# One turn of fourteen pairs in place of two turns of seven in an attention loop

**Profiler page.** One profiled execution on the slowest core, in us unless ns is written; L12 is line 12 of the kernel. 1 busy time (PEld: TensorE's weight loads), 2 busy tenths in 40 slices (PEclk: granted clock), 3 DMA queues, 4 the chain that ended last, 5 costly groups with the idle time before them and its releaser, 6 DMA issues.

```text
span 3607.1 us, 64958 instructions
## 1 busy us (share of the span) xinstructions
PE 3389.4 (94%) x21016; PEld 2130.0 (59%) x21017; DVE 1864.9 (52%) x3576; ACT 1587.5 (44%) x3366; POOL 1433.9 (40%) x1336
## 2 busy tenths in 40 slices
PE   2699999999999999999999999999389999999998
PEld 1466767667676676766767667675254444444443
DVE  4756565665656656566565665655762222222222
ACT  2455555555555555555555555554002222222222
POOL 1334444344443433434344343433414444444444
PEclk9899999999999999999999999999679999999999
DMA  4010000100000000000000000000224565665431
GB/s 158 15 22 14 18 18 23 22 14 18 15 25 22 14 19 14 27 19 17 18 14 27 18 17 18 14 20 6 54 73 93 127 174 125 185 152 112 77 71 31
DMA packets 115772, 173.10 MB, mean 48 GB/s; under 512 B 18065, under 2 KB 66815, under 8 KB 115507
## 3 DMA queue, kind: packets, MB, share of 16 engines
q1 hardware_dynamic: 79203, 93.41, 9.3%
q0 software_dynamic: 30000, 63.66, 9.3%
q10 hardware_dynamic: 6304, 12.58, 1.0%
HBM read 129.61 MB, written 48.35 MB: 49 GB/s over the span
## 4 chain that ended last, share of the span: by engine, by line
PE 83%; DVE 6%; DMA 3%; issue 3%; ACT 2%; POOL 0%; DVEq 0%; SPq 0%; POOLq 0%; ACTq 0%
PE ps_k L1409 12%; PE ps_s L1610 11%; PE ps_a L1461 11%; PE ps_a L1353 11%; PE ps_w L1439 8%; PE ps_s L1453 8%; PE ps_a L1377 7%; PE ps_k L1632 3%; PE ps_w L1632 3%; PE ps_a L1476 3%; DMA out<-o_tile,scatter_now 2%; PE ps_a L1525 2%; PE ps_w L1579 2%; PE ps_s L1608 1%; DVE s_max L1093 1%
## 5 line engine op out<-in xcount | busy, mean ns | idle before, releaser
L664 POOL TENSOR_TENSOR probs<-probs,p_inv 100x722 f32<-100x722 f32 x256 | 354.9, 1390 | 725.6 <-DVE p_inv L1102 725.5
L1409 PE MATMUL ps_k<-wk_sb,ctxT 128*128 128x512 f16 x2304 | 603.5, 380 | 3.1 <-issue 2.1
L858 ACT ACTIVATE probs<-ps_s,s_bias,rq 100x361 f32<-100x361 f32 x512 | 332.6, 652 | 415.4 <-DVE s_bias L1095 415.4
L1610 PE MATMUL ps_s<-w_ring,xT_tile 128*128 x1056 | 491.0, 608 | 0.0
L1461 PE MATMUL ps_a<-pT,ctx 128*128 128x400 f16 (+1 forms) x2304 | 413.4, 333 | 9.3 <-DVE ctxT L1020 9.3
L1439 PE MATMUL ps_w<-wo_sb,oT 128*100 128x512 f16 x1536 | 378.0, 383 | 1.2 <-DVE oT L1112 1.2
L755 POOL DMA_INDIRECT out<-o_tile,scatter_now x132 | 211.1, 1599 | 407.8 <-issue 282.2
L1313 DVE TENSOR_SCALAR g_min<-ps_s 128x256 f32<-128x256 f32 x132 | 56.0, 425 | 590.4 <-PE ps_s L1610 590.4
L1453 PE MATMUL ps_s<-kT,qT 128*100 128x361 f32 x1024 | 357.1, 470 | 3.4 <-ACT probs L858 3.4
L1106 DVE SCALAR_TENSOR_TENSOR pT<-ps_a,pT 128x400 f16<-128x400 f32 (+1 forms) x384 | 207.6, 568 | 293.9 <-ACT pT L868 293.7
L674 POOL TENSOR_SCALAR k_se<-k_ss,epsk 128x12 f32<-128x12 f32 x128 | 41.1, 321 | 768.9 <-DVE k_ss L1136 654.8
(11 more groups left out here) (212 smaller groups left out, 5267.0 us busy)
## 6 DMA issues: line engine op xcount, KB each, us to landing
w_ring<-in_L_ffn_w_gate SPq DMA_DIRECT2D x32, 512.0 KB, 4.5
w_ring<-in_L_ffn_w_up SPq DMA_DIRECT2D x32, 512.0 KB, 5.5
w_ring<-in_L_ffn_w_down SPq DMA_DIRECT2D x32, 512.0 KB, 6.4
ctx_whole<-in_ctx SPq DMA_DIRECT2D x32, 256.0 KB, 2.8
x_in<-in_x SPq DMA_DIRECT2D x32, 200.0 KB
x1xn<-in_x SPq DMA_DIRECT2D x32, 200.0 KB
out<-x1xn SPq DMA_DIRECT2D x32, 200.0 KB
xn_rows<-x1xn SPq DMA_DIRECT2D x32, 200.0 KB
```

The source lines that it names most:

```text
L664: pool.tensor_tensor(pr, pr, p_inv[:, parity, 2 * hp:2 * hp + 2].unsqueeze(2) .broadcast_to([SQ, 2, SK]), ALU.mult).then_inc(probs_ready, 1)
L858: act.activation(probs[:, (l - lag) % 2, h, :], ps_s[0:SQ, j, 0:SK], ACT.Exp, bias=s_bias[:, hp, j:j + 1], scale=rq[:, g, h, r:r + 1], acc ...
L1409: last = mm(ps_k[:, t, :], ctxT16[:, slot, CC * xp + c, 128 * t:128 * t + 128], wk16[:, l % NG, c, W_HALF[wp], :], start=(c == 0 and (xp, ...
L1610: last = mm(ps_gu[:, r, :], xT_tile[:, r, c, :], wr[:, ds(w + c * 2 * F, 2 * F)], start=False, stop=(c == MC - 1))
```

**Timings so far.**

- median of three runs: 3612.03 us (3610.57 to 3615.99)
- profiled execution, its own time: 3609.12 us
- its span: 3607.1 us, granted clock 0.978
- TensorE busy: 3389.4 us (94%), 21016 matmuls
- TensorE weight loads: 2130.0 us (59%)
- VectorE busy: 1864.9 us (52%)
- ScalarE busy: 1587.5 us (44%)
- GpSimd busy: 1433.9 us (40%)
- instructions: 64958
- DMA queue of kind "instruction", q8: 156 packets, 2.56 MB
- DMA queue of kind "instruction", q14: 109 packets, 0.89 MB

**Reference program.**

```python
# x (32, 100, 512), ctx_1024 (32, 361, 256)
q = (layernorm(x) @ Wq).reshape(B, Sq, 16, 128)
k = (ctx @ Wk).reshape(B, Skv, 16, 128)
v = (ctx @ Wv).reshape(B, Skv, 16, 128)
scores = einsum('bqhd,bkhd->bhqk', rmsnorm(q, gq), rmsnorm(k, gk)) * scale
out = einsum('bhqk,bkhd->bqhd', softmax(scores), v).reshape(B, Sq, 2048) @ Wo
x = x + tanh(g_xattn[0]) * out
x = x + tanh(g_ffn[0]) * experts(layernorm(x))   # top 4 of 32, each 512 -> 256 -> 512
```

**Modification.** The number of pairs in a turn of the loop.

The body of the loop holds fourteen pairs written out, where it held seven, and the loop goes through it once. `(PAIRS - 2) // TURN` is 1 where it was 2. The loop is still there, as a loop of one turn, on every engine. Nothing else is changed.

```diff
-TURN = 7
+TURN = 14
```

**Outcome.** About level: a run takes 0.18% less time than it did.

| | before | after |
|---|---|---|
| median | 3612.79 us (3609.91 to 3615.99, 20 runs) | 3605.58 us (3602.84 to 3614.64, 20 runs) |
| ratio | | 0.9982, 95% interval 0.9976 to 0.9988 |
| profiled execution, its span | 3607.1 us | 3604.2 us |
| instructions | 64958 | 59240 |
| TensorE busy | 3389.4 us | 3390.7 us |

The kernel is 7.2 us faster, 0.18%. The two profiled executions differ by 2.9 us only, so the traces hold less than half of what the medians show; the experiments come back to that.

A forecast was written before the change was run, and what follows sets the result against it. TensorE's own work was taken to bound the attention, so the jump's gap lies on the path that sets the end: 3612.0 - 2.2 = 3609.8 us. It predicted 3610 us, 3602 to 3620 us at 8 in 10.

The forecast's parts named there:

- The price of the jump: Between the last scores of one turn and the next turn's first keys: TensorE's idle 2.15 us goes, about 2.2 us saved.
- the account of what the change removes: In the loop: no matmul, transfer or wait of a tile goes, only one jump back, as the loop turns once.
- a shift of the code behind the loop: Among the experts: 10 us less or 42 us more; half the gaps grown, about 3631 us; slower by over 0.2%: 0.16.

The follow-up runs named there:

- a second trace: The kernel before, unchanged, run and profiled once more: 3607.87 us in one run, span 3605.9 us.
- the second 5.0 us: The changed kernel, unedited, measured again against the kernel before: 3606.65 us against 3611.62 us, ratio 0.9985, interval 0.9976 to 0.9994.

**Why it came out faster, and what the prediction had right.**

The kernel took 3605.6 us where it had taken 3612.8, ratio 0.9982. The forecast was 3610 us, a gain of 2.2 us too small to measure.

**The largest cause that the runs show is the jump back at the end of the first turn, 2.4 us; the second is arithmetic on the number of the turn, 1.5 us.** With two turns TensorE stood idle 2.15 us at the jump, and the pair of batches with the jump took 152.91 us where the others took 150.50. With one turn the gap is gone. Two runs showed that this is a cost of the jump. With the same two turns, but the jump announced to each engine at the head of the turn, the gap was gone while the jump was still taken, and the branch took TensorE's sequencer 0.50 us and not 3.82. With fourteen turns of one pair, thirteen jumps in place of one, the kernel took 27.2 us longer, 2.3 us a jump. In the trace of the kernel before, a packet of code on the queue q8 starts 1.0 us after TensorE's sequencer has come to the branch, and takes 1.4 us; from 1286 to 1297 us the two instruction queues carry eight packets, and four where the jump is announced. That TensorE waits there for the code at the target is the author's reading of these numbers, and no row shows the wait itself.

**The price of the jump was predicted well.** The prediction read the 2.15 us as the cost of the jump, on the path that sets the end. Measured from one pair to the next, by the starts of matmuls, the pair with the jump was 2.41 us longer than the others, and 2.20 us in a second trace.

**The step that failed is the account of what the change removes: one jump back and nothing else.** With two turns the number of the turn is known only at run time, and the engines compute awaited values from it in registers. With one turn it is the constant 0, and 5718 instructions fall away (ALU_OP alone goes from 6302 to 1035). On TensorE's path that is 0.1 us a pair: mostly 150.38 us where it was 150.50, and 1.5 us over the loop (2109.54 us from the 1400th to the 17250th matmul before, less 2.41 for the jump, less 2105.66 for the same matmuls after). It shows in gaps that come twice a pair, in front of the mix of the context 0.31 to 0.28 us, in front of the transposes of the keys 0.12 to 0.08. With no loop and no jump, but the arithmetic kept in registers, the gaps in front of the mix were back at 0.31 us and the first pairs at 150.50. The page of before could have told of such instructions: its 64958 are 14647 more than the 50311 that its engines were busy with (21016, 21017, 3576, 3366 and 1336).

**The rival, a shift of the code behind the loop, did not come.** The prediction allowed it up to 10 us of gain or 42 us of cost among the experts. The gaps before the first matmul of a tile in which TensorE waits for nothing that the profile shows are 9.9 us before and 9.8 us after, 24 of them in both, and everything behind the loop's stretch took 1204.6 and 1204.4 us before, 1204.9 and 1204.5 after.

**That the time fell near the forecast is in part luck.** The sum had one term of 2.2 us, and the gain was 7.2 us, over three times as much. The range from 3602 to 3620 us had room for it because of the 10 us that a shift of the code might have saved, and that was not where the gain came from.

**What stays open.** Jump and arithmetic together are 3.8 us, seen alike in two traces of each kernel. The first comparison has 7.2 us with an interval of 4.3 to 8.7, the second 5.0 us with 2.2 to 8.7; all 54 runs of before and all 31 of the changed kernel together have 6.0 us, with 4.7 to 7.6. So about 2 us of the gain are not explained. Some 0.3 us of them lie outside the span: a run's time less its span is 2.05 us on average before (34 runs that list both) and 1.75 after (31 runs). The rest stands in none of the traces. The two profiled executions of before were both quicker than its median, so a slower one was never looked at, and outside the loop the executions differ among themselves by 8 us (1496.5 to 1504.2 us). A jump that costs far more in some executions is unlikely: by whole runs, each of the twelve more jumps of fourteen short turns cost 2.3 us, 1.7 to 2.7 by the interval.

**What to carry to other kernels.**

Where one engine is busy without slack, a jump back can cost it in full, here 1.8 to 2.4 us with bodies of 150 and 1050 us, so count the jumps and not the turns' work: at 2 us in a body of 1050 us it is hardly worth a change, in one of 150 us it is over 1%. A loop that turns once was here also free of the arithmetic with the number of the turn, 5718 instructions in all; look at the count of instructions, not only of those that compute. And for effects of a few microseconds line two traces up instruction by instruction: undisturbed pairs of one kernel repeat to 0.1 us where whole runs scatter by several. A single pair of traces does not hold what the medians of twenty runs hold, though: the spans differed by 2.9 us here, the medians by 7.2.

**What was not expected of the hardware.**

- Announcing a jump at the head of the turn took the whole gap of 2.15 us away, with 1050 us between the announcement and the jump. At the end of the loop, where the jump is not taken, ScalarE stood 1.55 us, and the pair took 1.44 us longer; that this is the price of the announcement fits, but was not tested.
- TensorE's gap per jump was 1.6 to 2.1 us with a body of one pair and 1.9 to 2.15 with one of seven. A body seven times shorter did not make the jump free.
- After one of the thirteen gaps with a body of one pair, the longest with 2.09 us, TensorE's granted clock fell to 0.5, the lower of the two levels in the traces, for 3.4 us, and the pair took 2.0 us more than the others with a jump. After the other twelve, and after the gap of 2.15 us in the kernel before, it did not.
- The same stretch of 1132 matmuls takes 150.49 to 150.51 us in every undisturbed pair of two executions of the kernel before.
